# A first mixer whose driven term is made by ScalarE and turned back by TensorE, and a last layer whose low half of h is made by GpSimd

### Which function is being tuned?

```python
def step(state, inp):
    d, b, c, u = inp
    dA = jnp.exp(d[..., None] * A)
    state = state * dA + (d * u)[..., None] * b[:, None, :]
    y = jnp.einsum('bdn,bn->bd', state, c)
    return (state, y)
...
x = x + mixer0(ctx, layernorm(x))     # times silu(z), plus D * u
x = x + experts0(layernorm(x))        # 16 experts, top 4, H = 448
x = x + mixer1(ctx, layernorm(x))
x = x + experts1(layernorm(x))        # 64 experts, top 6, H = 32, and a shared expert
```

### Which lines change?

In the first mixer B is turned so that tokens lie on the partitions, and so is du (`turn_BT`, `turn_du`, copied to SBUF by ScalarE and VectorE). For each step ScalarE multiplies four 128x256 pieces of the turned du by a column of B (a scale per partition), and eight transposes of TensorE (`turn_dbu`) put the product into PSUM, where the scan reads it. The split of B into three bf16 parts falls away, and so do `rep` and `drive`. The rows of C are fetched by SyncE's queue, four ahead, and not by ScalarE's. The store of zeros to `yd`, on SyncE's queue, comes after these rows. In the last layer GpSimd makes h_lo, and the first half of the shared expert comes at groups 0 to 4, not 15 to 17.

```diff
@@ tensor, first mixer
-            def rep(h, n, q, S):
-                pe.wait_ge(dbu_done, S + 1)
-                pe.matmul(ps[:, 4 + q, :], sel3[:, bass.ds(n, 1)].to_broadcast([P, P]),
-                          bc3[:, h * HALF:(h + 1) * HALF], start=True, stop=True).then_inc(b_ready, 1)
+            def turn_du(h):
...
+                for m in range(4):
+                    for d in range(ND):
+                        at = (m % 2) * DI + d * P
+                        ins = pe.transpose(ps[:, (6, 2)[h] + m // 2, at:at + P],
+                                           du[:, d, h * HALF + m * P:h * HALF + (m + 1) * P], ident[:, :])
+                mark(ins, f"duT0_{h}")
+
+            def turn_dbu(q, S):
+                pe.wait_ge(dbT_done, S + 1)
+                pe.wait_ge(scan_done, S + 1)
+                for m in range(4):
+                    for d in range(ND):
+                        ins = pe.transpose(ps[:, 4 + 2 * q + d, m * P:(m + 1) * P],
+                                           dBT[:, q, m, d * P:(d + 1) * P], ident[:, :])
+                ins.then_inc(b_ready, 1)
...
+                def pair(j, h):
                     for q in range(RING):
+                        turn_dbu(q, j * RING + q)
+                        ysum(h, q, j * RING + q - RING)
@@ scalar, first mixer
             def step0(h, n, q):
                 S = n + h * NS
+                act.wait_ge(b_ready, S + 1)
+                for m in range(4):
+                    ins = act.activation(dBT[:, q, m, :], duT(h, m), ACT.Copy, scale=BT[:, 4 * h + m, bass.ds(n + 2 * NS, 1)])
+                ins.then_inc(dbT_done, 1)
                 act.wait_ge(scan_done, S + 1)
-                decay(0, h, n, q % RING).then_inc(da_ready, 1)
-                if not isinstance(S, int) or S + 2 < STEPS:
-                    act.wait_ge(hc_done, S + 1)
-                    c_row(S + 2, (q + 2) % CR)
+                decay(0, h, n, q).then_inc(da_ready, 1)
@@ vector, first mixer
-                            drive(dbu_ps, du[:, :, halves[h]], ps[:, 4 + q, :]).then_inc(dbu_done, 1)
+                def step(S, q):
+                    dve.wait_ge(b_ready, S + RING + 1)
+                    dve.wait_ge(da_ready, S + 1)
+                    dve.wait_ge(hc_done, S + 1)
+                    scan(q, ps[:, 4 + 2 * q:6 + 2 * q, :]).then_inc(scan_done, 1)
@@ sync
+            for t in range(CR):
+                c_row(t, t)
+            with sp.Fori(1, STEPS // CR) as i:
+                for q in range(CR):
+                    sp.wait_ge(hc_done, i * CR + q - CR + RING + 1)
+                    c_row(i * CR + q, q)
@@ tensor, last layer
                 up1(0)
+                shared_up1(0)
                 earlier1(0)
...
-                          15: (shared_up1, 0), 17: (shared_down1, 0), 19: (shared_up1, 1), 22: (shared_down1, 1)}
+                beside = {4: (shared_down1, 0), 5: (turn_xn, 1, 1), 6: (logits, 1, 1, gate1, E1, 7), 11: (earlier1, 1),
+                          13: (turn_w1, 1), 17: (shared_up1, 1), 20: (shared_down1, 1)}
@@ gpsimd, last layer
+            def rest_h1(n):
+                pool.wait_ge(g_hhi, n + 1)
+                pool.tensor_tensor(h_lo[:, n % 2, :], hT[:, n % 2, :], h_hi[:, n % 2, :].bitcast(F32), ALU.subtract).then_inc(g_hlo, 1)
+
+            for n in range(HG):
+                rest_h1(n)
+                if n and n + 2 < HG:
+                    weights_lo(n + 2)
@@ vector, last layer
             def weighted1(n):
...
+                if n >= 2:
+                    dve.wait_ge(g_hlo, n - 1)
                 dve.tensor_tensor(hT[:, n % 2, :], hx[:, n % 2, :], ps[:, 6, :], ALU.mult).then_inc(g_h, 1)
-                dve.wait_ge(g_hhi, n + 1)
-                dve.tensor_tensor(h_lo[:, n % 2, :], hT[:, n % 2, :], h_hi[:, n % 2, :].bitcast(F32), ALU.subtract).then_inc(g_hlo, 1)
```

More of the change, by code:

```diff
@@ L33, in build @@
 def build(nc, x, ctxT, in_projT, ssm_par, x_projT, dt_projT, gate0T, up0T, down0T,
-          gate1T, sh_upT, sh_down, grp1, ident_in, sel3_in, tri_in, sel64_in, steps_in, out):
+          gate1T, sh_upT, sh_down, grp1, ident_in, tri_in, sel64_in, steps_in, out):
     NL = 2
@@ L80, in build @@
         ident = sb("ident", [P, P])
-        sel3 = sb("sel3", [P, 2 * NS], BF16)
         tri = sb("tri", [P, 2, P], BF16)
@@ L98, in build @@
         delta = sb("delta", [P, ND, TOK])
-        bc3 = sb("bc3", [P, TOK], BF16)
         negA = sb("negA", [P, NL, ND, NS])
@@ L153, in build, with duT @@
         zero = ysb[:, 0, :]
+        dBT = dBu[:, :, :, :].rearrange("p r d t -> p r (d t)").rearrange("p r (j c) -> p r j c", c=DI)
+        BT = th[:, :, :].rearrange("p r n -> p (r n)")[:, 0:TT * 64].rearrange("p (j n) -> p j n", n=64)
+        def duT(h, m):
+            return t0[:, m // 2, h * HALF + m % 2 * DI:h * HALF + (m % 2 + 1) * DI]
         gb = [t.rearrange("p (j c) -> p j c", c=C) for t in
@@ L193, in build @@
         b_ready, da_ready = sem("b_ready"), sem("da_ready")
-        dbu_done, scan_done = sem("dbu_done"), sem("scan_done")
+        dbT_done, scan_done = sem("dbT_done"), sem("scan_done")
         hc_done, y_done = sem("hc_done"), sem("y_done")
@@ L218, in places @@
             return {n: i + 1 for i, n in enumerate(" ".join(names).split())}
-        PE = places("xin0_0 xin0_1 xdbl0_0 xdbl0_1 dtp0_0 dtp0_1 y_init0 y_init1 yT0_0 yT0_1 xnT0_0 xnT0_1 logit0_0 logit0_1 pos0 xin1",
+        PE = places("xin0_0 xin0_1 xdbl0_0 xdbl0_1 dtp0_0 dtp0_1 BT0_0 BT0_1 y_init0 duT0_0 duT0_1 y_init1 yT0_0 yT0_1 xnT0_0 xnT0_1 logit0_0 logit0_1 pos0 xin1",
                     "xdbl1_0 xdbl1_1 dtp1_0_0 dtp1_0_1 dtp1_1_0 dtp1_1_1",
-                    "yT1_0 xnT1_0 logit1_0 yT1_1 pos1_0 wT1_0 xnT1_1 logit1_1 pos1_1 wT1_1 sh_up0 sh_dn0 sh_up1 sh_dn1")
-        AC = places("negA tap0_0 tap0_1 th_u0_0 th_u0_1 bc0_0 bc0_1 abs0_0 e0_0 abs0_1 e0_1 ln0_0 ln0_1 negA1 zh0 zth0 zg0 xnT0_0 xnT0_1 ex0 xin1 th_u1_0 th_u1_1 xdbl1_0 xdbl1_1",
+                    "yT1_0 xnT1_0 logit1_0 yT1_1 sh_up0 pos1_0 wT1_0 sh_dn0 xnT1_1 logit1_1 pos1_1 wT1_1 sh_up1 sh_dn1")
+        AC = places("negA tap0_0 tap0_1 th_u0_0 th_u0_1 bc0_0 bc0_1 abs0_0 e0_0 abs0_1 e0_1 BT0_0 BT0_1 ln0_0 ln0_1 negA1 zh0 zth0 zg0 xnT0_0 xnT0_1 ex0 xin1 th_u1_0 th_u1_1 xdbl1_0 xdbl1_1",
                     "v1_0_0 v1_0_1 abs1_0 e1_0 v1_1_0 v1_1_1 abs1_1 e1_1 ln1 y1_0 y1_1",
-                    "zth1_0 xnT1_0 zth1_1 xhi1_0 ex1_0 whi1_0 xnT1_1 xhi1_1 ex1_1 whi1_1 sh_th0 sh_th1")
-        DVE = places("zero hpar conv0_0 conv0_1 u0_0 u0_1 zstat0 consts bc0_0 zsc0 bc0_1 max0_0 w0_0 max0_1 w0_1",
[1 row of a table removed]
+                    "zth1_0 xnT1_0 zth1_1 xhi1_0 ex1_0 sh_th0 whi1_0 xnT1_1 xhi1_1 ex1_1 whi1_1 sh_th1")
+        DVE = places("zero hpar conv0_0 conv0_1 u0_0 u0_1 zstat0 consts zsc0 max0_0 w0_0 max0_1 w0_1",
[1 row of a table added]
                      "lsub0 sel0 slots0 blocks0 route0 conv1_0 conv1_1 u1 negA1 w1_0 w1_1 delta1 du1_0 du1_1",
                      "zstat1_0 zh1_0 yz1_0 nstat1_0 zstat1_1 xn1_0 zh1_1 yz1_1 sel1_0 route1_0 wlo1_0",
[1 row of a table removed]
[1 row of a table added]
         POOL = places("zero zr0 l0_1 delta0_1 du0_1 G0 nr0_0 nr0_1 y1 zr1_0 nr1_0 zr1_1 xlo1_0 nr1_1 xlo1_1")
@@ L275, in _ @@
             sp.dma_start(ident[:, :], ident_in).then_inc(s_in[2], 16)
-            sp.dma_start(sel3[:, :], sel3_in).then_inc(s_in[2], 16)
             sp.dma_start(tri[:, :, :], tri_in).then_inc(s_in[4], 16)
@@ L293, in _, with c_row @@
                 load_expert(q, q)
+            def c_row(t, q):
+                sp.dma_start(Csb[:, q, :], c0d[bass.ds(t, 1), :].to_broadcast([P, HALF])).then_inc(s_c0[q], 16)
+            for h in range(2):
+                sp.wait_ge(s_c0d[h], 16)
+            for t in range(CR):
[4 more added lines that the diff above has]
+                    c_row(i * CR + q, q)
             for q in range(WR):
@@ L379, in dtp1, with turn_BT @@
                                start=True, stop=True), f"dtp1_{d}_{h}")
-            def rep(h, n, q, S):
-                pe.wait_ge(dbu_done, S + 1)
-                pe.matmul(ps[:, 4 + q, :], sel3[:, bass.ds(n, 1)].to_broadcast([P, P]),
-                          bc3[:, h * HALF:(h + 1) * HALF], start=True, stop=True).then_inc(b_ready, 1)
+            def turn_BT(h):
+                pe.wait_ge(act_s.sem, AC[f"bc0_{h}"])
+                for m in range(4):
+                    ins = pe.transpose(ps[:, 4 + h, m * 64:(m + 1) * 64],
+                                       dtlo[0:64, h * HALF + m * P:h * HALF + (m + 1) * P], ident[0:64, 0:64])
+                mark(ins, f"BT0_{h}")
+            def turn_du(h):
+                if h == 0:
+                    pe.wait_ge(dve_s.sem, DVE["du0_0"])
+                else:
+                    pe.wait_ge(pool_s.sem, POOL["du0_1"])
+                for m in range(4):
[12 more added lines that the diff above has]
+                ins.then_inc(b_ready, 1)
             def ysum(h, q, S):
@@ L392, in ysum, with y_init @@
```

(111 more changed lines are left out.)

### What does the profiler show before the change?

The page is one execution under the profiler, slowest core; times in us unless marked ns, Lnnn a source line. Parts: engine busy times, 40 slices in busy tenths (PEclk is TensorE's granted clock), DMA queues, the critical chain, the costliest instruction groups (busy, mean ns, idle before and its releaser), DMA issues.

```text
span 705.1 us, 9251 instructions
## 1 busy us (share of the span) xinstructions
PE 557.5 (79%) x2292; PEld 363.8 (52%) x2293; DVE 508.5 (72%) x647; ACT 290.0 (41%) x511; POOL 379.7 (54%) x222
## 2 busy tenths in 40 slices
PE   3536765665729989999999999996066998999996
PEld 1212222222504556666666666664055786888885
DVE  3998899997683358888888888226677768666564
ACT  2475333330113665555555555332122343444442
POOL 0158666663077406889888888671540453343441
PEclk8667899998558999999999999999557999999999
DMA  9989322210023376868766774354301222323220
GB/s 286 342 257 345 103 74 74 74 59 1 0 99 117 107 237 191 271 213 284 224 224 226 221 265 163 117 160 129 95 3 42 68 71 65 89 68 108 80 67 31
DMA packets 58324, 99.68 MB, mean 141 GB/s; under 512 B 7072, under 2 KB 34800, under 8 KB 58296
## 3 DMA queue, kind: packets, MB, share of 16 engines
q1 hardware_dynamic: 26520, 51.52, 22.8%
q10 hardware_dynamic: 28512, 39.20, 17.9%
q0 software_dynamic: 3264, 8.61, 4.0%
HBM read 74.98 MB, written 24.33 MB: 141 GB/s over the span
## 4 chain that ended last, share of the span: by engine, by line
PE 58%; DVE 24%; ACT 5%; issue 4%; DMA 4%; POOL 3%; ACTq 1%; SPq 1%; DVEq 0%; POOLq 0%
PE ps L471 20%; PE ps L568 13%; PE ps L505 11%; DVE hs L1232 8%; DVE ps L1228 4%; PE ps L496 3%; PE ps L486 2%; DMA Csb<-c0d 1%; PE ps L390 1%; DVE u L1135 1%; POOL xd L1060 1%; POOL delta L1090 1%; PE ps L444 1%; DVE hT L1552 1%; DVE hx L1547 1%
## 5 line engine op out<-in xcount | busy, mean ns | idle before, releaser
L1022 POOL TENSOR_TENSOR hC<-hs,Csb 128x1024 f32<-128x1024 f32 x64 | 151.8, 2373 | 90.0 <-DVE hs L1232 85.5
L471 PE MATMUL ps<-ug,xdT 128*128 x376 | 160.2, 549 | 3.2 <-issue 1.3
L1232 DVE TENSOR_TENSOR_SCAN hs<-dA,ps 128x1024 f32<-128x1024 f32 x64 | 146.3, 2286 | 4.7 <-DVE ps L1228 1.5
L1096 POOL TENSOR_TENSOR w_lo<-g1w,w_hi 128x768 fp32r<-128x768 f32 x32 | 59.4, 1857 | 105.3 <-ACT w_hi L947 105.3
L755 ACT ACTIVATE dA<-delta,negA 128x510 f32<-128x510 f32 x128 | 84.7, 712 | 64.4 <-DVE hs L1232 58.6
L390 PE MATMUL ps<-hC,ident 128*128 128x512 f32 x128 | 68.4, 660 | 47.5 <-POOL hC L1022 47.5
L471 PEld LDWEIGHTS ps<-ug,xdT 128*128 128x128 f32 x376 | 67.4, 193 | 46.8 <-issue 45.2
L505 PE MATMUL ps<-dn,hT 112*128 x376 | 89.4, 380 | 2.2 <-ACT xdT L840 1.2
L1428 DVE SCALAR_TENSOR_TENSOR pg<-th,ps 128x448 f32<-128x448 f32 x47 | 29.1, 619 | 85.4 <-ACT th L832 85.1
L1079 POOL TENSOR_TENSOR y<-y,hC 128x1024 f32<-128x1024 f32 x32 | 75.4, 2356 | 2.5
L505 PEld LDWEIGHTS ps<-dn,hT 112*128 112x128 f32 x376 | 67.7, 190 | 10.6 <-issue 3.3
(11 more groups left out here) (204 smaller groups left out, 949.8 us busy)
## 6 DMA issues: line engine op xcount, KB each, us to landing
ug<-in_up0T SPq DMA_DIRECT2D x16, 896.0 KB, 5.0
g1w<-in_grp SPq DMA_DIRECT2D x32, 384.0 KB, 3.1
Bsb<-bcd ACTq DMA_DIRECT2D x35, 256.0 KB, 4.0
Csb<-bcd ACTq DMA_DIRECT2D x34, 256.0 KB, 3.9
Csb<-c0d ACTq DMA_DIRECT2D x32, 256.0 KB, 3.3
dn<-in_down0T SPq DMA_DIRECT2D x16, 448.0 KB, 6.8
xd<-ysb SPq DMA_DIRECT2D x1, 6400.0 KB, 21.3
xd_sb<-xd ACTq DMA_DIRECT2D x50, 128.0 KB, 3.7
```

The costliest lines, as they stand in the source:

```text
L471: ins = pe.matmul(ps[:, 2 + part, 0:H0], xdT[:, c % 2, kc, :], ug_flat[:, bass.ds(w * (KC * 2 * H0) + (kc * 2 + part) * H0, H0)], start=(k ...
L1022: return pool.tensor_tensor(hC[:, q, :, :], hs[:, q, :, :], Csb[:, c, :].unsqueeze(1).to_broadcast([P, ND, HALF]), ALU.mult)
L1096: pool.tensor_tensor(w_lo[:, q, :], g1w[:, q, :], w_hi[:, q, :].bitcast(F32), ALU.subtract).then_inc(g_wlo, 1)
L1232: return dve.tensor_tensor_scan(hs[:, q, :, :].rearrange("p a b -> p (a b)"), dA[:, q, :, :].rearrange("p a b -> p (a b)"), driven.rearran ...
```

### What were the times without the change?

| | |
|---|---|
| time, median of 3 runs | 707.12 us |
| profiled execution, its own time | 706.96 us |
| span of its profile | 705.1 us |
| busy: PE, PE weight loads, DVE, ACT, POOL | 557.5, 363.8, 508.5, 290.0, 379.7 us |
| first mixer, DVE product du times B (L1228), 32 of them | 39.3 us, 1228 ns each |
| scan (L1232), both mixers, 64 of them | 146.3 us, 2286 ns each |
| decay dA (L755), 128 of them | 84.7 us, 712 ns each |
| last layer, DVE h_lo (L1554), 32 of them | 22.2 us, 693 ns each; 22.3 us idle before them, waiting for h_hi |
| last layer, GpSimd w_lo (L1096), 32 of them | 59.4 us, 1857 ns each |

### Faster or slower?

Change in run time: -2.6%.

The changed kernel takes 688.46 us (median of 4 runs, 688.41 to 689.56) against 707.37 us (4 runs, 706.79 to 708.26). The ratio is 0.9735, with a 95% interval of 0.9719 to 0.9752. The profiled execution has a span of 686.7 us, against 705.1 us.

What follows compares the result with a forecast made beforehand. The prediction took ScalarE to bound the first mixer in place of VectorE, and TensorE most of the last layer. It summed 707.1 - 3.5 (mixer) - 7.5 (last layer) = 696 us, range 687 to 704.

Steps and rivals of the forecast that it cites:

- the first mixer: All 32 steps of the first mixer: a net gain of 3 to 4 us, entered in the sum as 3.5 us.
- the last layer: Last layer: a net gain of 7 to 8 us, entered in the sum as 7.5 us.
- ScalarE as the new bound: First mixer: ScalarE replaces VectorE as the bound, about 3.27 us a step, with TensorE and GpSimd just under it.
- the price of a scaled activation: First mixer, ScalarE: 0.47 us for each of four scaled activations, 1.88 us a step, plus 1.33 us for the decay and waits.
- the steady steps: First mixer, 25 steady steps: the shorter step of about 3.27 us returns about 8.5 us.
- TensorE's part of a step: First mixer, TensorE: eight transposes near 1 us plus 1.99 us for the y sum, just under ScalarE.
- What the start gives back: Start of the first mixer: turning du before step 0 and three gate activations put the eighth scan 5 us later.
- The shared expert's TensorE work: Last layer: half of this work, about 3.6 us, moves from the TensorE-bound stretch to where TensorE waited.
- The slower GpSimd at the very end: End of the last layer: the slower GpSimd costs 0.6 us.
- the 4 to 5 us that VectorE was to gain: Last layer, early groups: without waiting for h_hi and subtracting (0.69 us), VectorE's routing chain gains about 4 to 5 us.
- The slow case: First mixer: TensorE and ScalarE wait for each other, a step takes 3.8 us, kernel 709 us; slower overall given 0.08.
- An activation of 0.55 us: First mixer, ScalarE: at this cost per scaled activation the mixer loses 10 us, kernel 709 us; slower overall given 0.08.

### Why was the prediction right in direction and too small?

The prediction was 696 us with a range of 687 to 704; the kernel takes 688.46 us, near the lower end, a gain of 18.9 us where 11 were forecast. Two errors partly cancelled, and that was luck: by the traces the first mixer brought 15.1 us where 3.5 were forecast, and the last layer 4.5 us where 7.5 were.

**The main cause.** In the first mixer VectorE had to make the product B times du (1.23 us) and then scan (2.29 us) in each of 32 steps, with 3.62 us from step to step. The product now lies on ScalarE and TensorE, which had been idle for much of the step. The 24 steps from the 8th to the 32nd scan take 67.08 us instead of 86.84 (2.80 instead of 3.62 us each). With the mixer changed and the last layer as it was, the kernel took 693.5 us of 707.6, a ratio of 0.9814 where the whole change has 0.9735. That this was the way of the gain was foreseen, and so was ScalarE as the new bound with TensorE just under it. The time from the first to the 32nd scan fell from 117.0 to 95.0 us. With six transposes a step instead of eight it stayed at 94.8 us, with ScalarE waiting 0.2 us in all; three scaled activations instead of four gave 94.6 us, and both together 90.7 us.

**The step that failed: the price of a scaled activation.** It was put at 0.47 us, from eight activations with two pointer operands in 4.0 us, and the step at 3.27 us; that gave 8.5 us back over the steady steps. The trace after has four in 1.60 us before the next one starts, 0.40 us each, and two decays in 1.22 us, not the 1.33 us that end to end of the pair shows. The step is 2.82 us, and the steady steps gave 19.8 us. Of the error of 0.45 us a step 0.28 is the four activations, 0.11 the decays, and 0.06 the waits that were allowed for and aren't there. TensorE's part of a step was put too high in the same way, at 1.99 us for the sum of y and near 1 for the transposes; it takes 1.72 and 0.87 us when they follow one another. An activation with one pointer has a record of 493 ns, but the next begins 400 ns after it: durations overstate the pace of an engine that overlaps its instructions, and starts of consecutive ones give it. The Trainium skill, page "ScalarE: Activation LUTs", section "What ACT_TABLE_LOAD costs", states 186 ns plus 0.833 ns per element, 93 ns for each pointer operand, and an overlap of 93 ns between neighbours. For 256 elements and one pointer that gives an estimate of 492 ns long and 399 ns apart, and the trace agrees with 493 and 400.

**What the start gives back** came out near the forecast, in part by luck. The turning of du before the first step and the three gate activations on ScalarE's path were to put the 8th scan 5 us later; it starts 4.6 us later (79.52 against 74.88 us). The gate activations do lie on the path, with 7.5 us. But ScalarE has no gap from its first scaled activation on, so with the forecast's 3.27 us a step the 8th scan would have come about 3 us later still (7 x 0.45, an estimate). And the number is from one pair of traces: with the last layer's subtraction put back on VectorE, which leaves the mixer as it is, the 8th scan started at 76.99 us. The first scan is 6.9 us later; but in the kernel before the first product with C had waited for its rows until 50.12 us (a transfer of 10.48 us on the chain), so less than that was lost.

**The transfers of the rows of C** had no term in the sum. With ScalarE as the bound, their place matters: with the issues and their waits back in ScalarE's queue, and the store of zeros early again, the mixer's scans took 4.2 us more (99.28 us from first to last instead of 95.03). About half of it was one wait for GpSimd's product ahead of an issue. The kernel took 691.6 us, but its four runs lay between 689.1 and 696.3. In the kernel before, ScalarE had had time for them.

**The last layer was put too high**, at 7 to 8 us; it gave 4.5, and 0.7 us of that came already with the first mixer alone changed. Two of the terms held. The shared expert's TensorE work (3.6 us) left the stretch where TensorE has no gaps, and with it placed early the time from the 13th to the 32nd group fell by 3.8 us (91.21 to 87.39). The slower GpSimd at the very end was put at 0.6 us and cost 0.9. What failed is the 4 to 5 us that VectorE was to gain in the first 12 groups (66.6 us in the kernel before; the 62 us of the forecast hold 11 of them) by no longer waiting for h_hi and subtracting: it gained 2.4 us there (66.81 to 64.42), and 0.6 us were lost in the later groups. Moving the subtraction was worth 0.8 us of the layer on the whole (175.47 against 174.66 us), too little for the timed runs: with it back on VectorE the kernel took 688.65 us on one chip (ratio 0.9755, interval 0.9715 to 0.9794), the changed kernel 688.46 us on another (0.9735). One reason shows in the traces: GpSimd's added operation came to stand beside the routing on VectorE, where three operations took 5.55 us, and 2.81 us with the subtraction left on VectorE. And one cost had no term: the downward half of the shared expert's work (1.92 us) didn't move to where TensorE waited but into these first groups, where TensorE was already busy 56.28 of 62 us and is now busy 58.93. Placed early, the shared expert made the first 12 groups 0.8 us longer (65.99 to 66.81).

**The slow case** that was feared, TensorE and ScalarE waiting for each other until a step takes 3.8 us, didn't come: ScalarE had 0.6 us of idle time before all its decays. An activation of 0.55 us was given as a second way to the same loss, 10 us in the mixer. That doesn't add up: the forecast's own sum then gives a step of 3.59 us, as long as before, and so a loss of the start's 5 us and not of 10. The 1.2 us that the stages between the two changed ones took more have not been explained and may be chance, as those stages took 0.2 to 1.6 us more in four traces after the change, against a single one before.

### What carries over to other kernels?

- When work is moved to an engine that overlaps its instructions, price it by the distance between the starts of consecutive instructions of the same kind and operands, not by the length of a record or of a group.
- After a move, sum the work of every engine in the step. Here ScalarE has 2.82 and TensorE 2.60 us, and cutting either alone brought 0.5 us or less of the mixer's time while cutting both brought 4.3 us; an experiment that lightens one engine and sees nothing has not shown that the engine is free.
- A transfer's issue in the queue of the engine that has become the bound, and even more the wait that stands ahead of it, can cost time that it didn't cost before. And work moved "to where the engine waits" must be checked against the busy time of the stretch it lands in.

### What did the runs show of the hardware?

VectorE and GpSimd held each other up in the last layer. A VectorE scan of 128x256 with both inputs in SBUF took 2.40 us beside a GpSimd subtraction of 2.40 us, and 0.68 us without one. A 128x256 product took 2.02 us beside another GpSimd subtraction (1.84 us) and 0.42 us without. VectorE's operations that read one input from PSUM kept their 0.69 us with GpSimd at work (one ran from 568.75 to 569.44 us, inside a GpSimd subtraction from 568.57 to 570.42), and so did the mixer's scan, 2.286 us in both kernels, beside GpSimd's product with C. The Trainium skill, page "SBUF — State Buffer", section "SBUF: two separate sides", has the pair of ports that the two share as an exclusive lock, taken for a whole instruction by a VectorE operation with two SBUF inputs against a GpSimd one that reads SBUF. The rows agree, and they show it on the path: three of the routing's operations took 2.7 us longer.

GpSimd took 1.306 us for the 128x512 subtraction that VectorE made in 0.693 us. Eight transposes of 128x128 in fp32 took 0.87 us on the chain at a granted clock of 1.00, and 1.97 us in the first steps, where the mean granted clock of the stretch from 44 to 75 us was 0.69.
